# Storing the source one-hots once and loading them in both emissions of a four-layer graph network

## The chip, the cores and the metric

One of the eight cores of a Trainium2 chip runs the whole program in one launch. The metric is device time in microseconds (us). Engines: TensorE (PE; PEld is its weight loads), VectorE (DVE), ScalarE (ACT), GpSimd (POOL) and SyncE (SP), which only issues transfers here.

## The reference

12,500 nodes with 32 features, 400,000 edges. Four layers follow each other, each adding to x and normalising it: attention, flows, a spline convolution, and a mean over neighbours. What matters here is that layers 1 and 3 need rows of the source node of every edge (shortened):

```python
# layer 0
e = s_src[src] + s_dst[dst]; e = leaky(e)
out0 = segment_sum(h[src] * softmax_over_dst(e), dst)
# layer 1
flow_fwd = concat([x[dst], x[src], edge_attr]); flow_bwd = concat([x[src], x[dst], edge_attr])
h = relu(flow @ Wf1 + bf1) @ Wf2 + bf2          # for both directions
flow_total = segment_sum(h, concat([dst, src]))
# layer 2
h = sum over 4 corners of segment_sum(basis * x[src_or_dst], row * 25 + idx)
# layer 3
neigh_mean = segment_sum(x[src], dst) / count
x = layernorm(x + relu(concat([x, neigh_mean]) @ W + b))
```

## The kernel before

Edges are kept in groups of four (TPC), 128 groups (one per partition) to a chunk of 512 edges. There are 944 chunks (CHX). They exist in two orders: order A, where all edges of a chunk have a destination in one block of 128 nodes, and order B, where all have a source in one block. Data computed in order B is written to DRAM by one pass and fetched in order A by the next, by an indirect transfer of GpSimd.

To read rows of nodes for the 512 edges of a chunk without a gather, the kernel uses one-hots: `onT[node, edge]` is 1 where the edge has that node. It is made in two steps. `spread_rows` (L163, four matmuls of TensorE) copies each edge's node number to all partitions into PSUM, and `by_node` (L169, one VectorE instruction of 128x512, `is_equal`) compares it with the partition number. Then `read` multiplies `onT` with the block's table; its block number comes from registers, loaded four chunks at a time (`load_blocks`, L122).

Order B's one-hots are made three times for the same edges. First in the record pass of layer 0 (tiles `..._sb`, L663 to L754), which also gathers each edge's record (POOL, L695) to learn its source. Then in the two calls of `emit` (L1152): `fs` for layer 1 (L1359: three bf16 parts of a table of 128 columns, 12 matmuls a chunk, L1191; 512 f32 results a partition, written by two ScalarE copies that swap halves, L1210 and L1211; 256 KB a chunk to `flow_src`) and `xs` for layer 3 (L1902: one bf16 table of 96 columns, 4 matmuls, L1195; one ScalarE copy, L1213; 96 KB a chunk to `x3_src`). The one-hots of order A are made once, stored in `dst_one_hots` and loaded again in other passes (`onT_e`, L921).

Each engine runs its own program of its queue in order, written by `staggered`: in turn t it runs each stage for chunk t minus that stage's lag. Semaphores count finished chunks; a count begun at 2 means that two buffers are free at the start. `RING` is 4 and `DEEP` is 8 buffers. In `emit`, SP only stores, PE alternates spread and read, ACT copies out, DVE makes one-hots.

Of the kernel before, what the change touches and what calls it, by code (L numbers as in the profile page):

```python
# [14 lines left out]
P = 128  # L15
# [5 lines left out]
TPC = 4  # L21
# [35 lines left out]
def build(nc, t):  # L57

    with ExitStack() as top:
# [35 lines left out]
        dst_one_hots = dram("dst_one_hots", (CHX, P, CE), BF16)  # L95
        flow_src = dram("flow_src", (GX, TPC * 2 * FH))
# [568 lines left out]
        with ExitStack() as ctx:  # L665
            idx = sbuf(ctx, "idx_sb", [P, DEEP, 1], I32)
            rec = sbuf(ctx, "rec_sb", [P, DEEP, TPC, REC])
            onT = sbuf(ctx, "onT_sb2", [P, 2, CE], BF16)
# [3 lines left out]
            rec_in, kept = sems(ctx, "b_rec", DEEP), sems(ctx, "b_kept", DEEP)  # L672
# [3 lines left out]
            with nc.Block() as block:  # L676
                @block.sync
                def _(sp):
                    for r in range(DEEP):
                        sp.sem_inc(kept[r], 16)  # L680

# [4 lines left out]
                    staggered(sp, (0, store), chunks=CHX, ring=DEEP)  # L686
                    for r in range(DEEP):
                        sp.wait_ge(kept[r], 16 * (CHX // DEEP + 1))

# [32 lines left out]
                def _(pe):  # L722
# [5 lines left out]
                    def read(c, u, r):  # L728
# [4 lines left out]
                        for j in range(TPC):  # L733
                            for k in range(3):
                                last = pe.matmul(ps_r[r % 2][:, j * SW:(j + 1) * SW], onT[:, r % 2, j * P:(j + 1) * P],
                                                 S_parts[:, bass.ds(b, 1), k, :].rearrange("p o f -> p (o f)"),
                                                 start=k == 0, stop=k == 2)
# [5 lines left out]
                def _(dve):  # L743
# [3 lines left out]
                    def by_nodes(c, u, r):  # L747
# [3 lines left out]
                        by_node(onT[:, r % 2, :], ps_i[r % 2][:]).then_inc(onT_ok, 1)  # L751
# [400 lines left out]
        def emit(name, table, width, out_dt, dest, summed_parts, swap):  # L1152

            with ExitStack() as ctx:
                onT = sbuf(ctx, f"onT_{name}", [P, 2, CE], BF16)
                rows = sbuf(ctx, f"rows_{name}", [P, RING, TPC, width], out_dt)
                ps_i = [psum(ctx, f"ps_i_{name}{k}", 512) for k in range(2)]
                ps_x = [psum(ctx, f"ps_x_{name}{k}", 512) for k in range(2)]
                kept = sems(ctx, f"{name}_kept")
                spread_ok, onT_ok, read_ok, rows_ok = (sem(ctx, f"{name}_{n}") for n in ("spread", "onT", "read", "rows"))  # L1160
                dest_chunks = dest.rearrange("(c p) w -> c p w", p=P)
                with nc.Block() as block:
                    @block.sync
                    def _(sp):
                        for r in range(RING):
                            sp.sem_inc(kept[r], 16)
# [5 lines left out]
                        staggered(sp, (0, store), chunks=CHX)  # L1172
                        for r in range(RING):
                            sp.wait_ge(kept[r], 16 * (CHX // RING + 1))

                    @block.tensor
                    def _(pe):
                        def spread_ids(c, u, r):
                            pe.wait_ge(onT_ok, c + 1)
                            spread_rows(pe, ps_i[r % 2], src_rel, c).then_inc(spread_ok, 1)  # L1180

                        def read(c, u, r):
                            load_blocks(pe, blk_b, c, r)
                            pe.wait_ge(onT_ok, c + 3)
                            pe.wait_ge(rows_ok, c + 1)
                            b = block_of(pe, r)
                            for j in range(TPC):
                                o = onT[:, r % 2, j * P:(j + 1) * P]
                                if summed_parts:
                                    for k in range(3):  # L1190
                                        last = pe.matmul(ps_x[r % 2][:, j * width:(j + 1) * width], o,  # L1191
                                                         table[:, bass.ds(b, 1), k, :].rearrange("p o f -> p (o f)"),
                                                         start=k == 0, stop=k == 2)
                                else:
                                    last = pe.matmul(ps_x[r % 2][:, j * width:(j + 1) * width], o,  # L1195
# [849 lines left out]
```

## Time and profile before

| | |
|---|---|
| median of 3 runs | 21968.16 us (21961.81 to 21981.75) |
| profiled execution | 21961.12 us, span 21959.4 us |
| PE, PEld busy | 18190.3 us (83%), 15607.1 us (71%) |
| DVE, ACT, POOL busy | 14912.7 (68%), 6064.6 (28%), 10813.1 us (49%) |
| mean granted TensorE clock | 0.794 of full speed |
| DMA | 2163.01 MB, 99 GB/s over the span |

The passes run one after another, with a barrier between them, so each has its own bound, and shares of the whole span say little about one pass. The numbers that count are those of a pass divided by its 944 chunks. A granted clock of 0.50 is 1.2 GHz and 1.00 is 2.4 GHz. A busy PE is not PE at its peak, as matmuls overlap; the pitch at which weight loads follow each other is the better measure.

### The profile page before, as it was taken

Reading aid. Unit: us, or ns where it says so; the run is one execution under the profiler, and the core shown is the slowest. Engines: PE = TensorE matmul, PEld = TensorE weight load, DVE = VectorE, ACT = ScalarE, POOL = GpSimd, SP = SyncE. Lnnn points to the kernel's source line nnn. Section 1 sums busy time; section 2 is a strip of 40 time slices with the busy share of each in tenths; the row PEclk is TensorE's granted clock in tenths of the full one; section 3 lists DMA queues with packets and bytes.
Section 4 is the critical chain, followed back from the end, with each engine's and each line's share of the span. In section 5 each row is a group of like instructions: output and inputs, shape, how many; then the busy total and the mean of one; then the engine's idle time right before and its main releaser. Section 6 shows DMA issues by size and latency. Waiting matters only on the chain. (4 is left out here: it accounts for less than half of the span.)

```text
span 21959.4 us, 646255 instructions
## 1 busy us (share of the span) xinstructions
PE 18190.3 (83%) x170338; PEld 15607.1 (71%) x170339; DVE 14912.7 (68%) x35240; ACT 6064.6 (28%) x21497; POOL 10813.1 (49%) x12590
## 2 busy tenths in 40 slices
PE   9887877778888879888899998779999987778433
PEld 9777777766667767767777777667999986555322
DVE  7777777765459978865555555666888876656665
ACT  0111111113335532224433332113444431134211
POOL 0677777776656656610033334762222247700575
PEclk9655555555569999989999999998999999955555
DMA  3000000003356664444477775342333321312223
GB/s 121 20 24 24 24 24 24 24 23 86 89 109 170 170 127 125 124 106 183 183 221 229 229 228 155 102 88 61 84 84 85 84 68 49 48 59 84 73 70 57
DMA packets 2158238, 2163.01 MB, mean 99 GB/s; under 512 B 365594, under 2 KB 1863514, under 8 KB 2150490
## 3 DMA queue, kind: packets, MB, share of 16 engines
q1 hardware_dynamic: 1634906, 1330.94, 19.8%
q0 software_dynamic: 387328, 769.26, 15.6%
q10 hardware_dynamic: 135936, 61.93, 1.0%
q8 instruction: 39, 0.64, 0.0%
q14 instruction: 29, 0.24, 0.0%
HBM read 1330.55 MB, written 830.18 MB: 98 GB/s over the span
## 5 line engine op out<-in xcount | busy, mean ns | idle before, releaser
L498 POOL DMA_INDIRECT edges_a<-rec_s,slot x3136 | 3296.0, 1051 | 1590.6 <-issue 1579.0
L1411 POOL DMA_INDIRECT rows<-flow_src,idx x944 | 905.9, 960 | 3076.6 <-ACT idx L1421 3053.5
L557 PE MATMUL ps_l<-places,onT_s 98*128 98x98 f32 x6272 | 1932.6, 452 | 0.0
L1247 POOL DMA_INDIRECT rows_xd<-x_src,idx_xd x944 | 1015.9, 1076 | 1616.8 <-ACT idx_xd L1257 1405.9
L557 PEld LDWEIGHTS ps_l<-places,onT_s 98*128 98x128 f32 x6272 | 1723.0, 336 | 33.5 <-issue 0.2
L1742 PE MATMUL ps_v<-w_lo,U_lo 128*128 128x160 f32 x7552 | 1721.1, 310 | 0.0
L1744 PE MATMUL ps_v<-w_hi,U_hi 128*128 128x160 f32 x7552 | 1642.5, 299 | 0.0
L1497 DVE TENSOR_TENSOR pre<-ps_h,rows 128x512 f32<-128x512 f32 x944 | 652.8, 691 | 940.5 <-PE ps_h L1462 921.3
L930 POOL DMA_INDIRECT rows_e<-s_src_rows,idx_e x944 | 1010.2, 1070 | 548.3 <-issue 354.7
L836 PE MATMUL ps_s_sa<-ident,rows_sa 128*128 128x128 f32 x7552 | 1097.7, 289 | 198.2 <-DVE s_max L872 126.0
L612 DVE TENSOR_TENSOR picked<-ps_l,on_src_s 128x392 f32<-128x392 f32 x784 | 444.0, 566 | 1191.0 <-PE ps_l L559 1191.0
L1332 PE MATMUL ps_s_pb<-on_pb,rows_pb 128*32 128x128 f32 x7552 | 958.9, 273 | 339.7 <-DMA rows_pb<-spline_msgs,idx_pb 287.6
L1744 PEld LDWEIGHTS ps_v<-w_hi,U_hi 128*128 128x128 f32 x7552 | 1230.9, 190 | 0.0
L1332 PE MATMUL ps_s_fb<-on_fb,rows_fb 128*65 128x128 f32 x7552 | 980.2, 276 | 285.9 <-DMA rows_fb<-flow_back,idx_fb 225.3
L169 DVE TENSOR_SCALAR onT_sb<-ps_i_sb,node_id 128x512 bf16<-128x512 f32 x944 | 708.4, 750 | 743.8 <-PE ps_i_sb L163 734.8
L1270 PE MATMUL ps_s_xd<-rows_xd,on_xd 128*128 128x96 bf16 x3776 | 462.1, 273 | 905.3 <-DMA rows_xd<-x_src,idx_xd 835.6
L1742 PEld LDWEIGHTS ps_v<-w_lo,U_lo 128*128 128x128 f32 x7552 | 1205.0, 190 | 0.0
L799 POOL DMA_INDIRECT rows_sa<-s_src_rows,idx_sa x944 | 890.8, 944 | 627.8 <-ACT idx_sa L813 354.8
L548 PE MATMUL ps_same<-onT_sb 98*128 98x128 bf16 x3136 | 475.0, 306 | 854.5 <-ACT onT_sb L514 854.5
L695 POOL DMA_INDIRECT rec_sb<-edges_a,idx_sb x944 | 890.1, 943 | 580.6 <-issue 306.6
L836 PEld LDWEIGHTS ps_s_sa<-ident,rows_sa 128*128 128x128 f32 x7552 | 920.6, 191 | 357.6 <-DVE s_max L872 253.9
L970 PE MATMUL ps_s_e<-on_e,H_e 128*33 128x128 f32 x7552 | 1025.7, 280 | 158.7 <-DVE sums_T L133 127.1
(284 smaller groups left out, 48712.6 us busy)
## 6 DMA issues: line engine op xcount, KB each, us to landing
flow_src<-rows_fs SPq DMA_DIRECT2D x944, 256.0 KB
onT<-dst_one_hots SPq DMA_DIRECT2D x1888, 128.0 KB
flow_back<-H SPq DMA_DIRECT2D x944, 130.0 KB
dst_one_hots<-onT_sa SPq DMA_DIRECT2D x944, 128.0 KB
onT_e<-dst_one_hots SPq DMA_DIRECT2D x944, 128.0 KB
rec<-edges_a SPq DMA_DIRECT2D x1888, 64.0 KB
x_src<-rows_xs SPq DMA_DIRECT2D x944, 96.0 KB
s_src_rows<-rows_sb SPq DMA_DIRECT2D x944, 66.0 KB
```

Source lines behind the costliest of these rows:

```text
L498: pool.indirect_dma_start(rows_a, bass.IndirectOffsetOnAxis(ap=slot[:, r, j:j + 1], axis=0), rec[:, r, j, :], None).then_inc(scattered[r], 16)
L557: pe.matmul(ps_l[r % 2][:, j * NB:(j + 1) * NB], onT[:, r % RING, j * P:(j + 1) * P], before, start=True, stop=False)
L695: pool.indirect_dma_start(rec[:, r].rearrange("p j w -> p (j w)"), None, edges_a, bass.IndirectOffsetOnAxis(ap=idx[:, r, :], axis=0)).then ...
L799: pool.indirect_dma_start(rows[:, r].rearrange("p j w -> p (j w)"), None, s_src_rows, bass.IndirectOffsetOnAxis(ap=idx[:, r, :], axis=0)). ...
L836: last = pe.matmul(ps_s[r % 2][:, j * P:(j + 1) * P], rows[:, r, j, D:D + 1].to_broadcast([P, P]), ident[:], start=True, stop=True)
L930: pool.indirect_dma_start(rows[:, r].rearrange("p j w -> p (j w)"), None, s_src_rows, bass.IndirectOffsetOnAxis(ap=idx[:, r, :], axis=0)). ...
L970: last = pe.matmul(ps_s[r % 2][0:D + 1, 0:P], H[:, r % RING, j, :], on[:, r, j, :], start=j == 0, stop=j == TPC - 1)
L1247: pool.indirect_dma_start(rows[:, r].rearrange("p j w -> p (j w)"), None, source, bass.IndirectOffsetOnAxis(ap=idx[:, r, :], axis=0)).then ...
L1332: last = pe.matmul(ps_s[r % 2][0:width, 0:P], rows[:, r, j, :], on[:, r, j, :], start=j == 0, stop=j == TPC - 1)
L1411: pool.indirect_dma_start(rows[:, r, :], None, flow_src, bass.IndirectOffsetOnAxis(ap=idx[:, r, :], axis=0)).then_inc(rows_in[r], 16)
L1742: pe.matmul(o, U_lo[:, r % 2, j * P:(j + 1) * P], w_lo[:].rearrange("k a o -> k (a o)"), start=True, stop=False)
L1744: last = pe.matmul(o, U_hi[:, r % 2, :], w_hi[:, j, :, :].rearrange("k a o -> k (a o)"), start=False, stop=True)
```

## The change

A DRAM tensor `src_one_hots` (944 x 128 x 512 bf16, 128 KB a chunk) is added. The record pass stores its one-hots into it by SP, ahead of the row store, from a ring of 8 buffers in place of 2; VectorE waits for the store of 8 chunks before. Both emissions no longer spread ids and compare them: SP loads the stored one-hots into a ring of 8. The row stores are issued by ScalarE. In `xs` VectorE copies the rows; in `fs` the results lie in two PSUM banks, and ScalarE copies the first (the first two edges of each group of four), VectorE the second. The rings of the row tiles grow from 4 to 8.

```diff
--- before.py
+++ after.py
+        src_one_hots = dram("src_one_hots", (CHX, P, CE), BF16)
...
# the record pass
-            onT = sbuf(ctx, "onT_sb2", [P, 2, CE], BF16)
+            onT = sbuf(ctx, "onT_sb2", [P, DEEP, CE], BF16)
...
+                    def store_one_hots(c, u, r):
+                        sp.wait_ge(onT_ok, c + 3)
+                        sp.dma_start(src_one_hots[c], onT[:, r, :]).then_inc(on_kept[r], 16)
 
                     def store(c, u, r):
                         sp.wait_ge(rows_ok, c + 3)
                         sp.dma_start(dest[c], rows[:, r].rearrange("p j w -> p (j w)")).then_inc(kept[r], 16)
 
-                    staggered(sp, (0, store), chunks=CHX, ring=DEEP)
+                    staggered(sp, (0, store_one_hots), (3, store), chunks=CHX, ring=DEEP)
...
                         dve.wait_ge(read_ok, c + 1)
-                        by_node(onT[:, r % 2, :], ps_i[r % 2][:]).then_inc(onT_ok, 1)
+                        went_on(dve, dve_went_on)
+                        dve.wait_ge(on_kept[r], came(u, 1, DEEP))
+                        by_node(onT[:, r, :], ps_i[r % 2][:]).then_inc(onT_ok, 1)
...
# emit
+            banks = 2 if TPC * width >= 512 else 1
+            n, h = TPC // banks, width // 2
-                onT = sbuf(ctx, f"onT_{name}", [P, 2, CE], BF16)
-                rows = sbuf(ctx, f"rows_{name}", [P, RING, TPC, width], out_dt)
-                ps_i = [psum(ctx, f"ps_i_{name}{k}", 512) for k in range(2)]
-                ps_x = [psum(ctx, f"ps_x_{name}{k}", 512) for k in range(2)]
+                onT = sbuf(ctx, f"onT_{name}", [P, DEEP, CE], BF16)
+                rows = sbuf(ctx, f"rows_{name}", [P, DEEP, TPC, width], out_dt)
+                ps_x = [[psum(ctx, f"ps_x_{name}{k}{s}", 512) for s in range(banks)] for k in range(2)]
...
+                def keep(eng_copy, r, s):
+                    x = ps_x[r % 2][s][:, 0:n * width].rearrange("p (j w) -> p j w", j=n)
+                    out = rows[:, r, s * n:(s + 1) * n, :]
+                    if not swap:
+                        return eng_copy(out, x)
+                    eng_copy(out[:, :, 0:h], x[:, :, h:])
+                    return eng_copy(out[:, :, h:], x[:, :, 0:h])
...
-                        def store(c, u, r):
-                            sp.wait_ge(rows_ok, c + 3)
-                            sp.dma_start(dest_chunks[c], rows[:, r].rearrange("p j w -> p (j w)")).then_inc(kept[r], 16)
+                        def load(c, u, r):
+                            if reused(c, DEEP):
+                                sp.wait_ge(read_ok, c - DEEP + 1)
+                                went_on(sp, sp_went_on)
+                            sp.dma_start(onT[:, r, :], src_one_hots[c]).then_inc(onT_in[r], 16)
...
-                        def spread_ids(c, u, r):
-                            pe.wait_ge(onT_ok, c + 1)
-                            spread_rows(pe, ps_i[r % 2], src_rel, c).then_inc(spread_ok, 1)
...
-                            pe.wait_ge(onT_ok, c + 3)
-                            pe.wait_ge(rows_ok, c + 1)
+                            if banks == 2:
+                                pe.wait_ge(act_rows, c + 1)
+                            pe.wait_ge(dve_rows, c + 1)
+                            pe.wait_ge(onT_in[r], came(u, 1, DEEP))
...
-                        staggered(pe, (0, spread_ids), (1, read), chunks=CHX)
+                        staggered(pe, (0, read), chunks=CHX, ring=DEEP)
...
+                        def keep_first(c, u, r):
+                            act.wait_ge(read_ok, c + 1)
+                            act.wait_ge(kept[r], came(u, 1, DEEP))
+                            keep(act.copy, r, 0).then_inc(act_rows, 1)
+
+                        def store(c, u, r):
+                            if banks == 2:
+                                act.wait_ge(act_rows, c + 3)
+                            act.wait_ge(dve_rows, c + 3)
+                            act.dma_start(dest_chunks[c], rows[:, r].rearrange("p j w -> p (j w)")).then_inc(kept[r], 16)
+
+                        if banks == 2:
+                            act.sem_inc(act_rows, 2)
+                            staggered(act, (0, keep_first), (2, store), chunks=CHX, ring=DEEP)
+                        else:
+                            staggered(act, (0, store), chunks=CHX, ring=DEEP)
...
-                        def by_nodes(c, u, r):
-                            dve.wait_ge(spread_ok, c + 1)
-                            went_on(dve, dve_went_on)
-                            dve.wait_ge(read_ok, c + 1)
-                            by_node(onT[:, r % 2, :], ps_i[r % 2][:]).then_inc(onT_ok, 1)
+                        def keep_last(c, u, r):
+                            dve.wait_ge(read_ok, c + 1)
+                            went_on(dve, dve_went_on)
+                            dve.wait_ge(kept[r], came(u, 1, DEEP))
+                            keep(dve.tensor_copy, r, banks - 1).then_inc(dve_rows, 1)
```

What the queues hold in the loop of the layer 1 emission `fs`, and in the record pass. First TensorE in `fs`, one chunk before (`ps_i_fs` is the spread, `ps_x_fs` the read):

```order
L163 MATMUL ps_i_fs<-identb,src_rel 128x128
L1184 REGISTER_ALU
L125 ISA
L1191 MATMUL ps_x_fs<-flow_parts,onT_fs 128x128
L1191 ISA
L1191 MATMUL ps_x_fs<-flow_parts,onT_fs 128x128
L1191 ISA
L1191 MATMUL ps_x_fs<-flow_parts,onT_fs 128x128 x10
L163 ISA
```

and now:

```order
L1207 MATMUL ps_x_fs<-flow_parts,onT_fs 128x128 x10
L1198 REGISTER_ALU
L126 ISA
L1207 MATMUL ps_x_fs<-flow_parts,onT_fs 128x128
L1207 ISA
L1207 MATMUL ps_x_fs<-flow_parts,onT_fs 128x128
L1207 ISA
L1207 MATMUL ps_x_fs<-flow_parts,onT_fs 128x128 x10
```

The four spread matmuls and their four register instructions are gone; one read follows the other. ScalarE's queue in the same loop held two copies a chunk (of 128x4x64); now:

```order
L1179 COPY rows_fs<-ps_x_fs 128x2x64
L1180 COPY rows_fs<-ps_x_fs 128x2x64
L1230 ISA
L1230 DMA flow_src<-rows_fs 128x512
L1222 REGISTER_ALU
```

Half the columns, and the store of an earlier chunk (lag 2) behind the copies. SP in the record pass had one store a chunk (`s_src_rows`), and has now:

```order
L686 DMA src_one_hots<-onT_sb 128x512
L690 ISA
L690 DMA s_src_rows<-rows_sb 128x132
L685 REGISTER_ALU
L686 ISA
```

The one-hot store of chunk c stands ahead of the row store of chunk c-3.

## Rows read from the trace of the kernel before

**Rows 1.** Windows: busy us by engine (instructions), PE clock, DMA share, GB/s.
```profile
5300.00:6200.00 900.00, 767.25 (x9588) 588.38 (x9588) 449.12 (x600) 307.15 (x1797) 564.78 (x599) 0.50 0.35 89
6290.00:6390.00 100.00, 64.92 (x814) 49.71 (x812) 38.15 (x52) 23.51 (x149) 46.95 (x50) 0.50 1.03 66
9700.00:10900.00 1200.00, 1036.66 (x13391) 849.41 (x13388) 628.33 (x838) 541.34 (x1674) 0.00 (x0) 1.00 0.49 183
11250.00:13000.00 1750.00, 1730.39 (x15560) 1325.07 (x15557) 1033.63 (x2029) 661.20 (x2028) 639.74 (x677) 1.00 0.79 229
19450.00:20450.00 1000.00, 828.34 (x6824) 576.24 (x6822) 639.96 (x853) 408.63 (x853) 0.00 (x0) 0.50 0.25 84
7937.00:7938.00 1.00, 1.00 (x23) 0.93 (x23) 0.96 (x1) 0.00 (x0) 1.00 (x1) 0.50 0.99 268
```

**Rows 2.** Copies out of both emissions, by tile: duration min/median/max, first and last start.
```profile
L1210 ACT COPY rows_fs<-ps_x_fs x944: 372/372/375, 9639.1 to 10990.4; 128x256 f32<-128x256 f32 x189
...
L1213 ACT CAST rows_xs<-ps_x_xs x944: 479/479/481, 19382.8 to 20487.8; 128x384 bf16<-128x384 f32 x189
```

**Rows 3.** Timeline of PE weight loads in `fs`: start, length, then the instructions.
```profile
10303.49 0.82 PEld L1191 LDWEIGHTS ps_x_fs<-flow_parts,onT_fs 128*128 128x128 bf16 x12 [0.80 <-issue]
10304.27 0.27 PEld L163 LDWEIGHTS ps_i_fs<-identb,src_rel 128*128 x4
10304.61 0.82 PEld L1191 LDWEIGHTS ps_x_fs<-flow_parts,onT_fs 128*128 128x128 bf16 x12
10305.39 0.27 PEld L163 LDWEIGHTS ps_i_fs<-identb,src_rel 128*128 x4
10305.76 0.82 PEld L1191 LDWEIGHTS ps_x_fs<-flow_parts,onT_fs 128*128 128x128 bf16 x12
10306.64 0.47 PEld L163 LDWEIGHTS ps_i_fs<-identb,src_rel 128*128 x4
10307.40 0.81 PEld L1191 LDWEIGHTS ps_x_fs<-flow_parts,onT_fs 128*128 128x128 bf16 x12 [0.29 <-issue]
10308.17 0.27 PEld L163 LDWEIGHTS ps_i_fs<-identb,src_rel 128*128 x4
10309.26 0.81 PEld L1191 LDWEIGHTS ps_x_fs<-flow_parts,onT_fs 128*128 128x128 bf16 x12 [0.83 <-issue]
```

**Rows 4.** DMA queues, `fs`, 9700 to 10900 us: packets, MB, share of 16 engines.
```profile
q1 hardware_dynamic: 120571, 219.52, 48.5%
...
flow_src<-rows_fs SPq DMA_DIRECT2D x837, 256.0 KB
```

**Rows 5.** DMA queues, `xs`, 19450 to 20450 us.
```profile
q1 hardware_dynamic: 122909, 83.97, 25.2%
...
x_src<-rows_xs SPq DMA_DIRECT2D x853, 96.0 KB
```

**Rows 6.** DMA queues, a pass that loads `dst_one_hots`, 8000 to 9200 us.
```profile
q1 hardware_dynamic: 108574, 98.87, 26.9%
...
onT_e<-dst_one_hots SPq DMA_DIRECT2D x754, 128.0 KB
```

**Rows 7.** Groups by line, whole span: count | busy us, mean ns | idle before.
```profile
L1721 ACT COPY U_hi<-ps_hi 128x128 f32<-128x128 f32 x944 | 255.8, 271 | 0.0
L1137 DVE CAST flow_parts<-ps_m 128x896 bf16<-128x896 f32 x14 | 15.1, 1081 | 5.2 <-PE ps_m L1122 5.2
```

**Rows 8.** A store issued by ACT, by tile: ns min/median/max.
```profile
L1725 ACTq DMA_DIRECT2D spline_msgs<-msg x944: 338/338/445, 15008.9 to 17932.3; - x189
```

**Rows 9.** Timeline of PE weight loads at the start of `fs`.
```profile
9637.59 1.23 PEld L1191 LDWEIGHTS ps_x_fs<-flow_parts,onT_fs 128*128 128x128 bf16 x12 [0.89 <-issue]
9638.78 0.47 PEld L163 LDWEIGHTS ps_i_fs<-identb,src_rel 128*128 128x128 bf16 x4
```

**Rows 10.** Waits of ACT and PE in `fs`, 9700 to 10900 us: total, times, longest.
```profile
ACT rows_fs L1210 <- PE ps_x_fs L1191: 658.9, 837, 1.2
...
PE ps_x_fs L1191 <- ACT rows_fs L1211: 136.6, 210, 0.7
```

More of the change, by code:

```diff
@@ L671, in build @@
             ps_r = [psum(ctx, f"ps_r_sb{k}", 512) for k in range(2)]
-            rec_in, kept = sems(ctx, "b_rec", DEEP), sems(ctx, "b_kept", DEEP)
+            rec_in, kept, on_kept = (sems(ctx, n, DEEP) for n in ("b_rec", "b_kept", "b_onkept"))
             names = ("b_idx", "b_rel", "b_spread", "b_onT", "b_read", "b_rows", "b_tick")
@@ L1152, in emit @@
         def emit(name, table, width, out_dt, dest, summed_parts, swap):
+            banks = 2 if TPC * width >= 512 else 1
+            n, h = TPC // banks, width // 2
             with ExitStack() as ctx:
[L1155 to L1161 removed]
+                onT = sbuf(ctx, f"onT_{name}", [P, DEEP, CE], BF16)
+                rows = sbuf(ctx, f"rows_{name}", [P, DEEP, TPC, width], out_dt)
+                ps_x = [[psum(ctx, f"ps_x_{name}{k}{s}", 512) for s in range(banks)] for k in range(2)]
+                onT_in, kept = sems(ctx, f"{name}_in", DEEP), sems(ctx, f"{name}_kept", DEEP)
+                read_ok, act_rows, dve_rows = (sem(ctx, f"{name}_{n}") for n in ("read", "act_rows", "dve_rows"))
+                dest_chunks = dest.rearrange("(c p) w -> c p w", p=P)
+                def keep(eng_copy, r, s):
[5 more added lines that the diff above has]
+                    return eng_copy(out[:, :, h:], x[:, :, 0:h])
                 with nc.Block() as block:
@@ L1198, in read @@
                             last.then_inc(read_ok, 1)
-                        staggered(pe, (0, spread_ids), (1, read), chunks=CHX)
+                        staggered(pe, (0, read), chunks=CHX, ring=DEEP)
                     @block.scalar
                     def _(act):
-                        def keep(c, u, r):
-                            act.wait_ge(read_ok, c + 3)
-                            act.wait_ge(kept[r], came(u, 1))
-                            x = ps_x[r % 2][:, 0:TPC * width].rearrange("p (j w) -> p j w", j=TPC)
-                            if swap:
-                                h = width // 2
-                                act.copy(rows[:, r, :, 0:h], x[:, :, h:])
-                                act.copy(rows[:, r, :, h:], x[:, :, 0:h]).then_inc(rows_ok, 1)
-                            else:
-                                act.copy(rows[:, r], x).then_inc(rows_ok, 1)
@@ L1215, in _ @@
-                        act.sem_inc(rows_ok, 2)
-                        staggered(act, (1, keep), chunks=CHX)
+                        for r in range(DEEP):
+                            act.sem_inc(kept[r], 16)
+                        def keep_first(c, u, r):
[7 more added lines that the diff above has]
+                            act.dma_start(dest_chunks[c], rows[:, r].rearrange("p j w -> p (j w)")).then_inc(kept[r], 16)
@@ L1218, in _ @@
+                        if banks == 2:
[3 more added lines that the diff above has]
+                            staggered(act, (0, store), chunks=CHX, ring=DEEP)
+                        for r in range(DEEP):
+                            act.wait_ge(kept[r], 16 * (CHX // DEEP + 1))
                     @block.vector
                     def _(dve):
-                        dve.sem_inc(onT_ok, 2)
@@ L1230, in emit @@
+                        dve.sem_inc(dve_rows, 2)
+                        staggered(dve, (0, keep_last), chunks=CHX, ring=DEEP)
             clear_semaphores()
```

21 lines of the change are left out of this document (8 added, 13 removed).

## The prediction

> **What bounds the kernel now.** The passes run one after another, so I read the three that the change touches, one at a time. First the starts of the copies, which give each emission's length: in `fs` 9639.1 to 10990.4 us, 1351.3 us over 943 steps = 1.433 us a chunk; in `xs` 19382.8 to 20487.8, 1105.0 / 943 = 1.172 us [rows 2]. Then the windows. In `fs` the clock is 1.00, DMA share 0.49, DVE 628 of 1200 us; in `xs` the clock is 0.50 and the DMA share 0.25 [rows 1]. No engine but PE is near full, and the waits agree: ACT waits 658.9 us for PE, PE only 136.6 us for ACT [rows 10].
>
> The timeline of the weight loads shows what PE does with a chunk [rows 3]. Twelve reads begin, then 0.78 us later the four spreads (0.88 once), and 0.34 to 1.09 us later the next reads. Four chunks take 10309.26 - 10303.49 = 5.77 us, of which 3.21 us are the pitch from a read group to its spread, and 2.56 us the pitch from a spread to the next read. Once in four chunks there is a gap of some 0.8 us (the registers with block numbers are loaded), and once one where a spread comes late.
>
> In the record pass 600 chunks take 900 us, 1.50 us each, at clock 0.50 with DMA share 0.35. Near its end 50 chunks (POOL's gathers, x50) take 100 us, 2.0 us each, and the DMA share is 1.03 at only 66 GB/s [rows 1]: there the DMA engines bound it, as the padding chunks gather the same rows again and again.
>
> **The change, part by part.**
>
> *PE in `fs`.* Four spreads a chunk go, with their registers. From the 2.56 us between spread and read of four chunks, 4 x 0.34 = 1.36 us go for certain, and the late spread (0.76 - 0.34 = 0.42 us) too. 5.77 - 1.36 - 0.42 = 3.99 us, or 1.00 us a chunk. Between two reads new register steps and one more wait may cost 0.1: PE asks for 1.00 to 1.10 us.
>
> *Transfers in `fs`.* This term decides. Today a 256 KB store costs 0.485 x 1200 / 837 = 0.695 us of all 16 engines [rows 4]. A load of 128 KB of one-hots of the same shape costs, in the pass that loads `dst_one_hots` today, 0.269 x 1200 / 754 = 0.428 us [rows 6]. With eight loads in flight at once the rate is 268 GB/s at share 0.99 [rows 1], 131072 / 268 = 0.489 us, which I take as its upper end. The sum is 1.123 to 1.184 us a chunk, just above PE. So what is late next is not PE but the transfers; I take 1.15 us. Saved: (1.433 - 1.15) x 944 = 267 us.
>
> *Transfers in `xs`.* The 96 KB store costs 0.252 x 1000 / 853 = 0.295 us [rows 5], with the load 0.723 to 0.784. I take 0.76 us. PE has 4 of its 8 matmuls left; its busy time of 828 us in 853 chunks, 0.97 us each [rows 1], falls by more than half, as the spreads are the wider ones (128 against 96 columns). It stays at 1.2 GHz in all likelihood and fits. Saved: (1.172 - 0.76) x 944 = 389 us.
>
> *The copies.* VectorE loses a 128x512 instruction a chunk (DVE busy 628 us for 838 in `fs`, 0.75 us each, rows 1) and gets one 128x384 cast in `xs`. The nearest row is 1081 ns for a 128x896 cast from PSUM [rows 7], in proportion 0.46 us, at most the 0.75 us of the wider instruction that goes. Both are within 0.76. In `fs` either engine has two copies of 128 columns at about 271 ns [rows 7], 0.54 us together, beside PE's next reads because there are two pairs of banks: half of (reads 0.98 + copies 0.54 + some signals) is 0.8 us, below 1.15. Nothing is paid there. If the copies were not hidden, 0.54 us would fall on each chunk of `fs`.
>
> *The issue of stores by ACT.* 338 ns each [rows 8], in its queue behind the copies, and it waits only for rows of two chunks before. 0.54 + 0.34 = 0.88 us is under 1.15. What is queued behind it are the next copies, and PE waits for those one round later. SP's load waits for the reads of 8 chunks before, some 8 x 1.15 = 9 us, and it has nothing else in its queue. Cost: nothing.
>
> *The record pass.* It gains a 128 KB store a chunk: by the nearest rows between 0.37 (half of the 256 KB store, plus a little as rows of 1 KB) and 0.43 us of DMA time. In its body the share goes from 0.35 to about 0.35 + 0.43 / 1.50 = 0.64, free space hides it. VectorE's new wait is for a store of 8 chunks (12 us) before; the signals it adds lie in DVE's idle half (449 busy of 900 us). Behind this wait stand the comparison, and PE's reads behind that. Bounds: 0 to 0.03 us x 944 = 28 us; I take 0. In the padded end (about 60 chunks, by 50 in 100 us over some 120 us) the engines are full, so the store is paid in full: 60 x 0.43 = 26 us. SP issues two stores a chunk at about a third of a us each, far below 1.5.
>
> *Sum.* 21961 - 267 - 389 + 26 = 21331 us by the profiled execution's own time; the median of the runs shown lies 7 us above it, so 21338 us.
>
> **A rule weighed.** For `fs` the rows of both kinds of transfer added give 1.15 us. The Trainium skill (DMA: Bandwidth & Descriptors, "Issuing engines are not separate DMA queues") says that transfers begun by different engines run on the same 16 DMA engines and interleave, so moving the stores to ScalarE saves issue time alone. The trace of before can't show this for large loads and stores together. By the same page's fabric ceiling of 435 GB/s, my estimate for the 384 KB of a chunk would be 0.90 us, less than PE's 1.00, and the emission would be bound by PE.
>
> **The rivals.**
>
> *A, transfers bound both emissions at the sum of their rows* (above), 21338 us. Own range: `fs` 1.10 to 1.20 us, `xs` 0.70 to 0.82, record pass 0 to 50 us: 21240 to 21460. For it: the costs are measured, and share 0.99 was reached by loads alone. Chance 0.50.
>
> *B, loads and stores overlap inside the engines.* The share passes 1 (1.03, rows 1), so a packet's time isn't exclusive. Then PE's 1.00 us bounds `fs`, and `xs` goes to its copy and read round, about 0.62 us. 0.433 x 944 = 409 and 0.552 x 944 = 521 us saved, 26 lost: 21961 - 904 = 21057, with the 7 us 21064. Against it: no stage in these rows moves more than 268 GB/s, and `fs` would need 384 KB a us. Full B has 0.12, a mean of A and B (about 21200) another 0.14.
>
> *C, PE's clock falls in `fs`.* PE would wait for transfers each chunk, and passes with little PE work (`xs`, the record pass) run at 0.50. At the start of `fs`, at the low level, twelve reads have a pitch of 1.19 us [rows 9], with 0.2 us between groups 1.4 us a chunk: only 31 us are saved there, 21961 - 31 - 389 + 26 + 7 = 21574 us. Against it: at the low level PE would be the bound again and dense, as it was in the first chunks, after which the clock rose. Chance 0.06.
>
> *D, a mix of reads and writes is slower than each alone.* The pass of layer 1 after `fs` moves 229 GB/s at share 0.79 [rows 1], 290 GB/s at a full share. At 290 the (384 + 224) KB = 622.6 KB (thousands) of both emissions' chunks take 2.15 us together against 2.605 now: 0.458 x 944 = 432 saved, 26 lost: 21562 us. Chance 0.14.
>
> *E, the same, but no more than 229 GB/s come through*, the most that any long stage shows: 2.72 us a pair of chunks, 0.115 x 944 = 109 us lost, with the 26 lost 135: 22103 us, slower than before. It decides below 622.6 / 2.58 = 241 GB/s. Against it: `fs` today moves 183 GB/s at a share of 0.49. Chance 0.03. That the one-hots are stored and yet not used, or that the loads are hidden behind something that stays, is excluded by the queues: no comparison is left in either emission. For smaller effects that leave it near before, 0.01.
>
> **How the numbers follow.** Predicted is A, 21338. The range for 8 in 10: below 21080 lies most of B's best case (0.09), above 21610 a bad D and E (0.08): 21080 to 21610. Within A alone 21240 to 21460. All but E and the remainder are faster by over 0.2% (44 us, about what a measurement of this kernel tells from none): 0.96 faster, 0.01 same, 0.03 slower.
>
> **What would show it.** In `fs` after: chunk pitch 1.15 us, DMA share near 1.0 and about 340 GB/s; PE waits for `onT_fs` by DMA. If PE's gaps are "issue" alone and the share is below 0.9, B holds. In `xs`: pitch 0.76, about 300 GB/s, clock 0.50. A clock of 0.5 within `fs` is C. In the record pass the body stays at 1.50 us and the end rises from 2.0 to 2.4 us a chunk. I am wrong if the body of the record pass gets longer, if the ACT store issue holds up the copies, or if a pass outside these three changes by over 20 us.

## The result and the profile after

The changed kernel takes 21222.07 us (median of 4, 21201.63 to 21225.43), the kernel before 21964.99 us (median of 4). The ratio is 0.9661, with a 95% interval of 0.9644 to 0.9677: 743 us or 3.4% faster. The profiled execution took 21201.63 us, with a span of 21199.9 us.

The four windows that answer to [rows 1], of the changed kernel (window and its length, busy us of PE, PEld, DVE, ACT and POOL with instructions, PE clock, DMA share, GB/s):

```profile
5300.00:6200.00 900.00, 762.99 (x9534) 584.75 (x9534) 447.11 (x597) 305.80 (x1788) 561.51 (x596) 0.50 0.64 175
6290.00:6390.00 100.00, 58.23 (x727) 44.54 (x725) 34.31 (x46) 21.89 (x138) 42.97 (x46) 0.50 1.03 123
9700.00:10600.00 900.00, 688.03 (x9912) 589.36 (x9912) 403.13 (x1650) 357.81 (x1650) 0.00 (x0) 1.00 1.02 361
19100.00:19700.00 600.00, 369.14 (x3169) 229.09 (x3168) 405.60 (x793) 0.00 (x0) 0.00 (x0) 0.50 0.98 303
```

VectorE's count tells the chunks: 1650 / 2 = 825 in 900 us of `fs`, 1.091 us each where it was 1.433 [rows 2], and 793 in 600 us of `xs`, 0.757 where it was 1.172. In both the DMA share is close to 1 (1.02 and 0.98), where it was 0.49 and 0.25. The clock kept its levels. The record pass has as good as its old body (597 chunks in 900 us, where it was 600) and a slower end: 46 gathers in 100 us, where it was 50.

The starts of the copies, by tile (duration ns min/median/max, first and last start), answer to [rows 2]:

```profile
L1179 DVE COPY rows_fs<-ps_x_fs x944: 291/292/293, 9639.3 to 10667.0; 128x128 f32<-128x128 f32 x189
...
L1178 DVE CAST rows_xs<-ps_x_xs x944: 547/557/558, 19026.8 to 19740.4; 128x384 bf16<-128x384 f32 x189
```

By the first instruction of each pass, `fs` went from 1363.0 to 1038.9 us (-324), `xs` from 1120.0 to 729.1 (-391), the record pass from 1455.6 to 1474.5 (+19). That is -696 of the -760 us between the two spans. The other 63 us are in passes whose code is unchanged: 14 ahead of the record pass, then 12, 14, 7 and 12 in the four passes that gather from `flow_src`, `flow_back`, `spline_msgs` and `x3_src`, and 5 in the rest. The profiled execution of the changed kernel was also its fastest, 20 us below the median, so by the medians (743 us) some 47 us are left for these passes.

What PE does in `fs` now, weight loads with start and length, answers to [rows 3]:

```profile
10205.07 1.48 PEld L1207 LDWEIGHTS ps_x_fs<-flow_parts,onT_fs 128*128 128x128 bf16 x24 [1.45 <-issue]
10206.99 1.48 PEld L1207 LDWEIGHTS ps_x_fs<-flow_parts,onT_fs 128*128 128x128 bf16 x24 [0.44 <-issue]
...
10213.81 1.48 PEld L1207 LDWEIGHTS ps_x_fs<-flow_parts,onT_fs 128*128 128x128 bf16 x24 [1.68 <-issue]
```

Reads of two chunks (24 loads) follow each other without a break, and between the pairs lie gaps of 0.35 to 0.54 us. Once in eight chunks, at the head of the loop, the gap is far longer: here 1.45 and 1.68 us. Who waits for whom in this stage (9700 to 10600 us; total us, times, longest):

```profile
ACT rows_fs L1179 <- PE ps_x_fs L1207: 542.4, 825, 2.7
...
PE ps_x_fs L1207 <- DVE rows_fs L1180: 149.0, 188, 1.6
```

```profile
SPq L88 <- PE ps_x_fs L1207: 314.0, 422, 2.1
```

No engine waits for a transfer here. SyncE's queue waits 314 of 900 us for PE, because the loads have filled their ring. By the semaphore updates in the trace, every load of the chunks 16 to 927 had landed at least 2.6 us before PE read it, and every store at least 0.8 us before its row buffer was wanted again; in `xs` both were at least 0.36 us early. So the transfers are busy and yet never late. The queues of the DMA engines in the same stretch (9700 to 10600 us; packets, MB, share of 16 engines) answer to [rows 4, 6]:

```profile
q10 hardware_dynamic: 118923, 216.54, 63.1%
q1 hardware_dynamic: 118927, 108.30, 38.4%
```

A store costs 0.631 x 900 / 825 = 0.688 us of all engines and a load 0.384 x 900 / 825 = 0.419, nearly what they cost alone before (0.695 and 0.428). The sum of 1.107 us is a little more than the chunk. A share near 1 looks like a bound, but the waits above say that it isn't one here.

### The profile page after: what moved, and what is told of

Its sections match the earlier page's. It is cut to its first block and busy times, and to the rows that moved or that the text cites. A ratio compares the mean times of both kernels' runs of the same rounds, so it can differ in the third digit from the quotient of the medians.

```text
span 21199.9 us, 632742 instructions
## 1 busy us (share of the span) xinstructions
PE 17335.7 (82%) x162786; PEld 14967.6 (71%) x162787; DVE 14430.3 (68%) x36184; ACT 5401.8 (25%) x20553; POOL 10759.6 (51%) x12590
```

## The experiments

The chunk times below are the length of a window over the chunks in it, counted by VectorE's copies unless said otherwise.

**Is it the transfers?** `no_loads` loads in the first ring alone:

```diff
-                            if reused(c, DEEP):
-                                sp.wait_ge(read_ok, c - DEEP + 1)
-                                went_on(sp, sp_went_on)
-                            sp.dma_start(onT[:, r, :], src_one_hots[c]).then_inc(onT_in[r], 16)
+                            if not reused(c, DEEP):
+                                sp.dma_start(onT[:, r, :], src_one_hots[c]).then_inc(onT_in[r], 16)
...
-                            pe.wait_ge(onT_in[r], came(u, 1, DEEP))
+                            pe.wait_ge(onT_in[r], 16)
```

> The changed kernel, but both emissions load one-hots only for the first eight chunks and read these again for all others (the later loads are left out). Theory T (the transfer engines bound both emissions): fs falls from 1.090 us a chunk to what PE and copies need, 0.95 to 1.03, with DMA share 0.65 to 0.72; xs falls from 0.757 to 0.60 to 0.68, share 0.45. Rival R (PE and the copy round bound, the full share is a coincidence): fs stays at 1.07 to 1.09 and xs at 0.74 to 0.76.

Its windows in `fs` and in `xs`:

```profile
9700.00:10500.00 800.00, 666.67 (x9625) 570.13 (x9622) 391.58 (x1604) 347.71 (x1605) 0.00 (x0) 1.00 0.70 263
19000.00:19600.00 600.00, 383.03 (x3288) 237.76 (x3288) 420.39 (x822) 0.00 (x0) 0.00 (x0) 0.50 0.40 135
```

`fs` takes 800 / 802 = 0.998 us, `xs` 600 / 822 = 0.730 us (21114 us in all, one run). So without its loads `fs` gets 0.093 us shorter, to the number that T had. In `xs` neither theory's number came: the loads cost only 0.027 us there, because the round of read and copy is itself 0.730 us long and not 0.60 to 0.68.

T's number isn't yet T's cause, and the weight loads say where the 0.093 us were. In `no_loads`:

```profile
10201.67 1.49 PEld L1205 LDWEIGHTS ps_x_fs<-flow_parts,onT_fs 128*128 128x128 bf16 x24 [0.69 <-issue]
...
10209.67 1.49 PEld L1205 LDWEIGHTS ps_x_fs<-flow_parts,onT_fs 128*128 128x128 bf16 x24 [0.72 <-issue]
```

Over the chunks 80 to 879 the gap at the head of the loop has a mean of 0.69 us here and of 1.40 us in the changed kernel. All other gaps agree within 0.01 us. (1.40 - 0.69) / 8 = 0.089 us a chunk is nearly the whole difference; in `xs` (1.15 - 0.93) / 8 = 0.028 is all of it. At the head PE's queue reads the block numbers of four chunks from `blk_b` in SBUF into registers. These are its loads in both kernels (ns min/median/max), first in the changed one (9700 to 10600 us), then in `no_loads` (9700 to 10500 us):

```profile
L123 PEldq TENSOR_LOAD <-blk_b x207: 328/782/1600, 9699.1 to 10597.1; - x104
```

```profile
L123 PEldq TENSOR_LOAD <-blk_b x201: 328/589/615, 9701.7 to 10500.0; - x101
```

Of the two in a turn of eight, the one at the head stands in PE's way. It takes 0.33 us each time in `no_loads` and 0.93 us in the median of the changed kernel, up to 1.60. The other one lies behind matmuls that still run, and its gap is the same in both (0.53 and 0.54 us). So the loads cost `fs` their 0.09 us by slowing a register load of PE, not by coming late. Why the register load gets slower isn't shown. It isn't the DMA share alone: in `sp_stores` below it took 0.33 us again, at a share of 0.81.

`one_part` makes PE's work in `fs` a third:

```diff
-                                    for k in range(3):
-                                        last = pe.matmul(out, o, table[:, bass.ds(b, 1), k, :].rearrange("p o f -> p (o f)"),
-                                                         start=k == 0, stop=k == 2)
+                                    last = pe.matmul(out, o, table[:, bass.ds(b, 1), 0, :].rearrange("p o f -> p (o f)"),
+                                                     start=True, stop=True)
```

> The changed kernel, but fs reads only the first of the three bf16 parts of the table (4 matmuls a chunk, two thirds of the sum left out). Theory T: fs stays at 1.07 to 1.10 us a chunk although PE has a third of the work, PE waits for the loads; xs unchanged. Rival R (PE bounds fs): fs falls to 0.8 us or below. The PE clock in fs may fall to 0.5 without cost.

Its window in `fs`, its queues, and who waits there (total us, times, longest):

```profile
9700.00:10500.00 800.00, 462.30 (x3144) 271.56 (x3142) 383.48 (x1570) 340.50 (x1570) 0.00 (x0) 0.50 1.06 386
```

```profile
q10 hardware_dynamic: 113193, 206.11, 67.4%
q1 hardware_dynamic: 113188, 103.08, 38.2%
```

```profile
ACT rows_fs L1179 <- DMA flow_src<-rows_fs: 451.4, 773, 0.7
```

800 / 785 = 1.019 us, with a third of the matmuls and a granted clock of 0.50 (21130 us, one run). The copies now wait for the stores of earlier rows, not for PE: a copy starts 0.08 us after the store of eight chunks before has landed. Neither number came. T's was to stay at 1.07 to 1.10, and R's 0.8 left out that the transfers would be the next bound. They need 1.02 us, less than the sum of their costs (1.107), with a share of 1.06: loads and stores overlap inside the engines a little. So the changed kernel's 1.09 lies above what the transfers need, and above the 1.00 of PE and the copies without loads.

**Deeper buffers.** If two PSUM buffers can't bridge a gap of PE's registers (or, as the run was argued when it was made, a burst of transfers), more buffers should take the excess away. `four_deep`:

```diff
-                ps_x = [[psum(ctx, f"ps_x_{name}{k}{s}", 512) for s in range(banks)] for k in range(2)]
+                ps_x = [[psum(ctx, f"ps_x_{name}{k}{s}", 512) for s in range(banks)] for k in range(4)]
...
-                            act.sem_inc(act_rows, 2)
+                            act.sem_inc(act_rows, 4)
...
-                        dve.sem_inc(dve_rows, 2)
+                        dve.sem_inc(dve_rows, 4)
```

(buffers by `r % 4`, and the stores wait for counts two higher).

> The changed kernel, but with four PSUM buffers a pass in place of two, in both emissions: TensorE may run four chunks ahead of the copies. Without loads fs took 0.998 us a chunk, with a third of PE's work 1.015 us, with both 1.090. Theory U (two bounds that lie close together add, since PE's gap of register loads and the bursts of the transfers can't be bridged with two buffers): fs 1.02 to 1.06, xs 0.74 to 0.76 (transfers), 30 to 70 us below the changed kernel. Rival (loads and stores together simply need 1.09 us beside a full PE): fs 1.08 to 1.09, total within 10 us of the changed kernel.

```profile
9700.00:10500.00 800.00, 669.33 (x9217) 557.35 (x9216) 375.62 (x1537) 333.24 (x1537) 0.00 (x0) 1.00 1.04 378
19100.00:19600.00 500.00, 319.19 (x2772) 201.10 (x2772) 359.62 (x694) 0.00 (x0) 0.00 (x0) 0.50 1.01 318
```

```profile
ACT rows_fs L1179 <- DMA flow_src<-rows_fs: 454.1, 747, 0.7
...
PE ps_x_fs L1207 <- DVE rows_fs L1180: 65.0, 66, 1.2
```

`fs` takes 800 / 768.5 = 1.041 us, `xs` 500 / 694 = 0.720, below even what was expected of it. The total is 21115.87 us, ratio to before 0.9624 (0.9611 to 0.9637), 106 us below the changed kernel, more than the 30 to 70 expected. The intervals of the two ratios don't overlap, so this version beats both kernels. U holds in its first half: the gap of the registers is what four buffers bridge. Its second half, bursts of transfers, isn't needed, as no transfer was late before. In the changed kernel PE seemed to wait 149 us for copies, but some 126 us of that are the gaps at the loop's head, where the copy that is named had ended 1.2 us before (median). Now PE reads ahead of the copies, and the copies wait for stores (454 us), again 0.08 us behind their landing: this run, not the changed kernel, is bound by the transfers in `fs`.

In `xs` it is another thing. SyncE's queue of loads (19100 to 19600 us) has next to no wait left:

```profile
SPq L88 <- PE ps_x_xs L1210: 1.2, 7, 0.3
```

It begins a load every 0.67 to 0.72 us, and once in eight after 1.02 us, 0.722 in the mean, and most reads start 0.24 us after their load has landed. So 0.72 us is the pace at which one queue issues these loads, at 318 GB/s. What the DMA engines could do in `xs` wasn't measured.

**Is it the copies?** `act_copies` gives all of them to ScalarE; `split_xs` sets `banks = 2` for `xs` too.

```diff
# act_copies (VectorE's block and the waits for it go too)
-                            keep(act.copy, r, 0).then_inc(act_rows, 1)
+                            for s in range(banks):
+                                last = keep(act.copy, r, s)
+                            last.then_inc(act_rows, 1)
...
# split_xs
-            banks = 2 if TPC * width >= 512 else 1
+            banks = 2
```

> The changed kernel, but ScalarE copies all rows of both emissions, and VectorE none. Copies of a chunk: four of 0.16 to 0.27 us in fs, one of 0.48 us in xs (VectorE took 0.557), and ScalarE issues the stores too. If the two engines' sharing matters in fs: 1.15 to 1.30 us a chunk instead of 1.090 (PE's floor and the transfers' floor are both near 1.0, so a longer round shows). If it is transfers alone: 1.09. xs: the round without loads was 0.730 us with VectorE's copy; with ScalarE's shorter one but its store issue in the same queue 0.70 to 0.80.

> The changed kernel, but xs too uses two PSUM banks a chunk: ScalarE copies one half of the columns, VectorE the other (fs is the same). Theory T2 (in xs the round of read and copy, 0.730 us without loads, sits just under the transfers): the copy goes from 0.557 to about 0.35 us, the round to about 0.62, and xs only to 0.72 to 0.75, as the transfers hold it (share 0.98 at 0.757). Rival (the round alone bounds xs): xs goes to 0.62 to 0.66, 90 to 120 us off the total.

The `xs` windows of `act_copies` (664 casts by ScalarE) and of `split_xs` (656 by each engine):

```profile
19100.00:19600.00 500.00, 314.86 (x2656) 192.52 (x2654) 0.00 (x0) 317.85 (x664) 0.00 (x0) 0.50 0.98 305
```

```profile
19100.00:19600.00 500.00, 312.43 (x2624) 189.88 (x2624) 227.29 (x656) 208.43 (x656) 0.00 (x0) 0.50 0.97 301
```

ScalarE alone: 21235 us (4 runs, ratio 0.9667, interval 0.9652 to 0.9681), `fs` 1.108 us by its 2888 copies in 800 us, `xs` 0.753. That VectorE takes half of layer 1's copies is worth 0.017 us a chunk, 16 of 324 us, less than the 1.15 that was the least expected of it. `split_xs`: 21221 us (ratio 0.9663, 0.9648 to 0.9677), `xs` 0.762 us. A copy of 0.36 in place of 0.557 us gains nothing, and neither expected number was reached. This doesn't say that the round of read and copy isn't the bound, as the edit put a copy into the queue that issues the stores. PE's waits in `xs` (19100 to 19600 us) name ScalarE's half and hardly VectorE's:

```profile
PE ps_x_xs L1210 <- ACT rows_xs L1178: 176.9, 391, 1.5
...
PE ps_x_xs L1210 <- DVE rows_xs L1178: 4.3, 8, 0.6
```

ScalarE's stores begin 0.70 to 0.72 us apart, once in eight 1.08. A `split_xs` with the stores issued elsewhere wasn't run.

**Packets or bytes?** `pairs_split` is `split_xs` and also stores and loads two chunks at once, with rows of 2 KB (the load shown; the record pass stores in the same way):

```diff
+                            if r % 2 == 1:
+                                return
...
-                            sp.dma_start(onT[:, r, :], src_one_hots[c]).then_inc(onT_in[r], 16)
+                            sp.dma_start(onT[:, r:r + 2, :].rearrange("p o e -> p (o e)"),
+                                         src_one_hots[bass.ds(c * (P // 2), P), :]).then_inc(onT_in[r // 2], 16)
```

> As split_xs, and one-hots are stored and loaded two chunks at a time, in rows of 2 KB instead of 1 KB (half as many packets for the same bytes). By the rows of the kernel before, 128 KB of a transfer with 2 KB rows cost 0.35 us, with 1 KB rows 0.43. Theory T2: xs 0.66 to 0.72 us a chunk, fs 1.03 to 1.07 (its PE floor is 0.998), record pass 5 us shorter: 60 to 130 us below the changed kernel. Rival (bytes, not packets, set the cost, or the reads from DRAM): no better than split_xs within 15 us.

```profile
q1 hardware_dynamic: 46318, 84.34, 58.2%
...
onT_xs<-src_one_hots SPq DMA_DIRECT2D x322, 256.0 KB
```

This is a miss: 21302 us (5 runs, ratio 0.9699, interval 0.9686 to 0.9712), 80 us slower than the changed kernel; `fs` 800 / 703.5 = 1.137, `xs` 500 / 644 = 0.776. A chunk's load still costs 0.582 x 500 / 644 = 0.452 us, with half the packets; in `xs` of the changed kernel it is 0.590 x 600 / 793 = 0.446. Bytes, not packets, set the cost of these loads. In `fs` the trace also shows where it got slower, in PE's register loads again (9700 to 10500 us):

```profile
L123 PEldq TENSOR_LOAD <-blk_b x176: 329/1028/1439, 9701.8 to 10498.6; - x176
```

Now the second one of a turn shows too: the gap before its chunk has a mean of 0.91 us, where it was 0.54. What in the larger loads does this (bursts, or four in flight in place of eight) wasn't tried apart.

**Which queue issues.** `sp_stores` moves the stores' issue back to SyncE (lag 3, behind the loads); ScalarE and VectorE copy as in the changed kernel.

```diff
-                        staggered(sp, (0, load), chunks=CHX, ring=DEEP)
+                        def store(c, u, r):
+                            if banks == 2:
+                                sp.wait_ge(act_rows, c + 3)
+                            went_on(sp, sp_went_on)
+                            sp.wait_ge(dve_rows, c + 3)
+                            went_on(sp, sp_went_on)
+                            sp.dma_start(dest_chunks[c], rows[:, r].rearrange("p j w -> p (j w)")).then_inc(kept[r], 16)
...
+                        staggered(sp, (0, load), (3, store), chunks=CHX, ring=DEEP)
```

> The changed kernel, but SyncE issues the row stores of both emissions again, behind the loads in one queue (lag 3). If the queue that issues matters (a load waiting for free buffers holds up stores, or one queue serves its packets in order): fs above 1.13 us a chunk, xs above 0.79. If the engines below are all that counts: fs 1.08 to 1.10, xs 0.75 to 0.77, total within 15 us of the changed kernel.

Its windows in `fs` and `xs`, and SP's timeline in `xs`:

```profile
9700.00:10900.00 1200.00, 812.41 (x9859) 620.75 (x9856) 401.35 (x1642) 356.16 (x1642) 0.00 (x0) 1.00 0.81 269
19500.00:20500.00 1000.00, 363.10 (x2912) 211.29 (x2912) 406.30 (x729) 0.00 (x0) 0.00 (x0) 0.50 0.55 167
```

```profile
20001.55 0.35 SPq L1200 DMA_DIRECT2D x_src<-rows_xs  x1
20002.16 0.34 SPq L1192 DMA_DIRECT2D onT_xs<-src_one_hots  x1
20002.83 0.35 SPq L1200 DMA_DIRECT2D x_src<-rows_xs  x1
```

22134.53 us, ratio 1.009 (1.0075 to 1.0106): the whole gain is gone and more. `fs` takes 1200 / 821 = 1.462 us and `xs` 1000 / 729 = 1.372, though the engines are only 0.81 and 0.55 busy. SP's queue shows no wait in `xs` and 19 of 800 us in `fs`. In `xs` it begins a transfer every 0.61 to 0.68 us, 0.69 in the mean with the longer step at the loop's head, and a chunk is two such steps. The 0.34 us that the record gives a transfer is half of what it takes the queue.

`sp_pairs` is `sp_stores` with the paired loads of `pairs_split`.

> As sp_stores (SyncE issues loads and stores of both emissions), but one-hots are stored and loaded two chunks at a time: 1.5 transfers a chunk on SP's queue in place of 2, for the same bytes. Theory I (each transfer costs its queue 0.69 us to issue, whatever its size): xs falls from 1.372 to about 1.03 us a chunk, fs from 1.462 to about 1.10 (then the transfer engines hold it). Rival (one queue serves its bytes more slowly than two): xs and fs stay within 0.05 us of 1.37 and 1.46.

```profile
19500.23 0.35 SPq L1200 DMA_DIRECT2D onT_xs<-src_one_hots  x1
19500.93 1.05 SPq L1209 DMA_DIRECT2D x_src<-rows_xs  x2
19502.33 0.35 SPq L1200 DMA_DIRECT2D onT_xs<-src_one_hots  x1
```

Its waits in `xs` (19500 to 20300 us):

```profile
SPq L88 <- DVE rows_xs L1184: 146.5, 250, 1.1
```

```profile
PE ps_x_xs L1232 <- DMA onT_xs<-src_one_hots: 539.8, 311, 2.4
```

22024 us (one run); `fs` 800 / 563 = 1.421 us by its stores, `xs` 1.286 by the starts of its copies (19349.9 to 20562.8 over 943). A transfer of 256 KB is followed by the next after 0.70 us, as one of 128 KB was: the issue cost doesn't go with size. But a quarter of a chunk's issues less gave only 0.041 us in `fs` and 0.086 in `xs`, and neither theory's numbers came in both. The in-order queue now waits for rows (147 of 800 us in `xs`) and PE for the loads behind it (540 us). So this run shows the price of an issue; that it is what holds `sp_stores` is shown by that run's own queue, which hardly ever waits.

**More loads.** `double_loads` loads each chunk a second time into a tile that nobody reads:

```diff
+                            sp.dma_start(again[:, r, :], src_one_hots[c]).then_inc(again_in[r], 16)
```

> The changed kernel, but each emission loads every one-hot chunk a second time, into a tile that nobody reads (128 KB more a chunk). Theory T: each emission's chunk gets longer by the whole cost of a load, 0.42 to 0.49 us: fs 1.51 to 1.58, xs 1.18 to 1.25 us. Rival R: less than 0.25 us more in each, as there was room.

```profile
9700.00:10900.00 1200.00, 853.82 (x10427) 696.07 (x10428) 424.31 (x1738) 376.78 (x1738) 0.00 (x0) 0.94 1.06 379
19400.00:20400.00 1000.00, 409.30 (x3280) 238.46 (x3280) 456.87 (x820) 0.00 (x0) 0.00 (x0) 0.50 0.96 296
```

`fs` 1200 / 869 = 1.381 us (+0.29, between the two theories), `xs` 1000 / 820 = 1.220 (+0.46, as T). The total is 21905 us, one run. This run doesn't tell T from R. SP's queue has two issues a chunk, 1.11 us at the least, and that queue waits 0.3 us in the whole window of `fs` and never in that of `xs`: the issue bounds this run, and that `xs` came out as T had it is a coincidence.

**The record pass, and the 63 us elsewhere.** `record_only` has the new record pass and the emissions of before; `alloc_only` only names the DRAM tensor; `touched` also sends 32 KB into it once.

```diff
# touched
+        src_one_hots = dram("src_one_hots", (CHX, P, CE), BF16)
+                    sp.dma_start(src_one_hots[0][:, 0:P], identb[:]).then_inc(touched, 16)
+                    sp.wait_ge(touched, 16)
```

> Only the record pass changed: it stores its one-hots, both emissions are those of before and nobody loads what was stored. Theory T (the store is hidden in the body and paid in the padded end): the record pass is 15 to 30 us longer, the emissions are as before, total +15 to +30 us. On the 7 to 14 us that the gathering passes lost each in the changed kernel: if they are as before here, it comes with the new emissions; if they are shorter here too, it comes with the stored tensor. Rival (the added wait of VectorE is in the path): the body rises from 1.50 us a chunk, total above +45 us.

> The kernel before, with the DRAM tensor src_one_hots named but never used. The passes that gather in the changed kernel and are the same code took 7 to 14 us less each (flows, flow_back, spline_msgs, the last one: 45 us in all). Theory P (where the DRAM tensors lie decides): these passes are 7 to 14 us shorter here too and the total is 30 to 60 us below the kernel before. Rival N (it is something else, or chance): within 10 us of before in each pass and 15 us in total.

> The kernel before, with src_one_hots in DRAM and one transfer of 32 KB into it at the start of the record pass, so that it can't be dropped. Theory P (the place of the DRAM tensors decides what the gathers cost): flow, flow_back and last pass are 5 to 13 us shorter than before, as in record_only (2507, 1457 and 1448 us against 2512, 1468 and 1457). Rival (it is the storing itself, or chance between programs): as before within 4 us each.

`record_only`: 21961.35 us against 21961.73 (ratio 1.0002, 0.9992 to 1.0011). The record pass is 1475.3 us long, 20 more than before, with a body of 596 chunks in 900 us, so DVE's new wait costs next to nothing. But the passes that gather are shorter here as well: 2506.7, 1457.2 and 1447.9 us against 2511.7, 1467.9 and 1457.1. They don't need the new emissions for it. `alloc_only` (ratio 1.0, 0.999 to 1.001) has 2512.8, 1474.1, 1454.4, `touched` (ratio 0.9998, 0.9989 to 1.0007) 2505.9, 1469.9, 1453.0. P's numbers come in neither, and N's 10 us hold in both; the 4 us that the rival of `touched` allowed are passed once, by 5.8. These are lengths from one execution each. What shortens these passes stays open; programs differ by such amounts in unchanged code (1692 to 1708 us in the layer 0 pass that loads `dst_one_hots`).

## Why the prediction was right

The forecast was 21338 us and the time 21222, inside the range and past the likely case's own (21240 to 21460), with a gain of 743 us where 630 were summed. (The ends of that case's own terms add to 21208 and 21466, so its lower end was set too high.) What leaves and what it saves was right: the spreads and comparisons go, and the emissions get shorter by 324 and 391 us, where 267 and 389 were said. The case behind the number, that the transfers bound both emissions, was wrong, and that the number is good in spite of it is partly luck.

- *PE in `fs`*, 1.00 to 1.10 us: `no_loads` gives 0.998, and the changed kernel's 1.091 is still PE's, with its copies. The subtraction in the timeline held. What it left out is that the register load, counted as it was, would take 0.93 us in place of 0.33 at the head of each loop: 0.089 x 944 = 84 us.
- *Transfers in `fs`*, taken as 1.15 and as the bound. Each cost was right (0.688 and 0.419 for 0.695 and 0.428), but they don't add to the end: where the transfers do bound, in `one_part` and `four_deep`, the chunk takes 1.02 and 1.04. In the changed kernel they don't bound. The sign that was named, PE waiting for `onT_fs` by DMA, didn't come; the trace has one such wait, 10.6 us at the start of the pass. The share of 1.02 came and misled. A had its bound too high by 0.11 to 0.13 us, and B, which named the right one, had PE too low by 0.09. The result lies between them, next to the "mean of A and B (about 21200)" that was given 0.14. The difference of 1.15 and 1.091 is 0.06 x 944 = 56 us of the 116.
- *Transfers in `xs`*, taken as 0.76, measured 0.757, with a share of 0.98 and 303 GB/s against the 300 expected. That is luck: the round of read and copy is 0.730 us long, and the slower register load adds 0.028. B named the round, and had it too short at 0.62. The next bound isn't the engines either, but SyncE's queue of loads at 0.722 (`four_deep`).
- *The copies*, nothing: held. VectorE's cast took 557 ns, between the bounds of 0.46 and 0.75.
- *The issue of stores by ACT*, nothing: right as a cost, and it missed what the edit is for. "SP issues two stores a chunk at about a third of a us each, far below 1.5" is wrong. The trace of the changed record pass shows SP's steps:

```profile
5501.49 0.33 SPq L686 DMA_DIRECT2D src_one_hots<-onT_sb  x1
5502.10 0.33 SPq L690 DMA_DIRECT2D s_src_rows<-rows_sb  x1
5502.82 0.33 SPq L686 DMA_DIRECT2D src_one_hots<-onT_sb  x1
```

  0.61 to 0.72 us from one to the next: two are over 1.3 of the 1.5 us. Had the loads and stores of the emissions shared one queue, the gain would have been lost. The rule weighed, of the Trainium skill (DMA: Bandwidth & Descriptors, "Issuing engines are not separate DMA queues"), is right that the engines below are shared: the queues' shares of 63.1% and 38.4% make up the full one. It calls the sequencer time saved usually small; here it was 0.37 us a chunk in `fs` and 0.61 in `xs`, 912 us of the total between the changed kernel and `sp_stores`. By the same page's ceiling of 435 GB/s my estimate was 0.90 us for a chunk of `fs`, with PE as the bound. PE is the bound, but no stage that was measured here reaches that rate; the highest is 386 GB/s, in `one_part`.
- *The record pass*, 0 in the body and 26 us in the end: 19 in all, and 20 in `record_only`. The end went to 100 / 46 = 2.17 us a chunk and not to 2.4: at a share of 1.03 the rate rose from 66 to 123 GB/s, so an engine that looks full of slow gathers still takes stores.
- *The clock* (C) stayed at 1.00 in `fs`. `one_part` shows what C would have cost in `fs`: at 0.50 with a third of the work, nothing. With the full work it wasn't tried.
- *D and E* fall: 361 GB/s came through in `fs`.
- *That no other pass changes by over 20 us* held for each, but together they gave 63 us between the two profiled executions, 47 by the medians, that the sum didn't have. That is the larger part of the remaining 60 us of error, and its cause is open.

## What to carry to other kernels

A DMA share near 1 doesn't make the transfers the bound. Look at whether anyone waits for them: here the queue of loads waited for PE (314 of 900 us) and every load was microseconds early. Then cost a stream twice: by the engines' share (length x share / count) and by the pitch at which one queue begins its transfers, and read that pitch from start to start in a stretch where the queue is free, not from the duration of the record. A part of a change that only moves issue to another engine can carry all of the gain.

Small reads in an engine's own queue, such as block numbers into registers, belong in the sum too, and their price can change when transfers are added. Deeper buffers bridged them here for 106 us. Loading the registers a turn earlier is the other cure to try; it wasn't run.

## What the runs showed that was not expected

The record of the granted clock can differ where the work doesn't. `alloc_only`, the code of before, has this window and this timeline of weight loads in the record pass:

```profile
5300.00:6200.00 900.00, 766.88 (x9583) 587.44 (x9582) 449.35 (x599) 307.32 (x1797) 564.44 (x599) 1.00 0.35 89
```

```profile
5604.70 0.61 PEld L736 LDWEIGHTS ps_r_sb<-S_parts,onT_sb 128*128 128x128 bf16 x12 [0.23 <-issue]
5605.33 0.47 PEld L164 LDWEIGHTS ps_i_sb<-identb,src_rel 128*128 x4
```

A clock of 1.00, where the kernel before shows 0.50 [rows 1], with the same 599 or 600 chunks. Four spreads take 0.47 us, as they did at the start of `fs` at the low level [rows 9], and not the 0.27 us that three of four take at the high one [rows 3]. The pitch of the loads is the surer sign, and a mean clock over the span (0.925 here, 0.794 before) isn't to be compared between runs.

The other surprises are the register load, 0.33 us without the loads of one-hots and 0.93 in the median with them, and the sum of shares: 1.06 at 386 GB/s. A share isn't a limit at 1. The same 1.03 stands beside 66 GB/s before and 123 GB/s after in the end of the record pass.
